# A fused attention and feed-forward kernel: constants and gate rows moved to ScalarE's DMA queue

**Trace summary.** How to read it: one execution, slowest core, us unless ns; L and a number is a source line. 1 busy time by engine, 2 the same in 40 slices (tenths; PEclk the granted TensorE clock), 3 DMA queues, 4 the chain that set the end, 5 groups by cost and what they waited for, 6 DMA issues and landing times.

```text
span 147.0 us, 2815 instructions; the slowest of 8 cores (143.9 to 147.0 us)
## 1 busy us (share of the span) xinstructions
PE 133.8 (91%) x961; PEld 122.3 (83%) x961; DVE 100.5 (68%) x349; ACT 97.1 (66%) x201; POOL 98.8 (67%) x102
## 2 busy tenths in 40 slices
PE   7977379989799999999999999999999999999950
PEld 5765268867579889999999999988989999999950
DVE  2993499699989489999564979600793508965563
ACT  4078249649569773689888777996526484967810
POOL 2455048905216997598899997999966755388071
PEclk9999978999999999999999999999999999999998
DMA  3784998000490000800600000000000000001032
GB/s 40 222 278 128 298 269 321 7 0 2 154 410 11 0 2 0 283 9 9 276 4 0 0 0 4 0 0 2 0 7 0 0 0 4 0 0 71 0 120 94
DMA packets 3855, 11.13 MB, mean 76 GB/s; under 512 B 641, under 2 KB 1410, under 8 KB 3074
## 3 DMA queue, kind: packets, MB, share of 16 engines
q1 hardware_dynamic: 3698, 10.83, 22.3%
q10 hardware_dynamic: 144, 0.13, 0.3%
HBM read 9.91 MB, written 1.05 MB: 75 GB/s over the span
## 4 chain that ended last, share of the span: by engine, by line
PE 76%; DMA 7%; DVE 5%; POOL 4%; ACT 3%; SPq 2%; issue 2%; DVEq 0%; ACTq 0%; POOLq 0%
PE ps_hid L567 9%; PE ps_hid L569 9%; PE ps_hid L568 9%; PE ps_acc L567 7%; PE ps_acc L568 7%; PE ps_acc L569 7%; DMA past<-x_past 4%; PE ps_gate L651 4%; PE ps_hid L711 3%; PE ps_T L601 3%; PE ps_out L670 3%; DMA gate_row_sb<-gate_row 2%; PE ps_gate L569 2%; PE ps_gate L567 2%; PE ps_gate L568 2%
## 5 line engine op out<-in xcount | busy, mean ns | idle before, releaser
L540 POOL TENSOR_TENSOR hid_lo<-past,hid_hi 128x512 fp32r<-128x512 f32 x30 | 40.6, 1358 | 18.6 <-ACT hid_hi L837 18.1
L1023 ACT ACTIVATE past<-ps_hid,cols_sb 128x256 f32<-128x256 f32 x46 | 19.2, 470 | 11.2 <-PE ps_hid L569 8.8
L837 ACT ACTIVATE hid_hi<-past 128x512 fp32r<-128x512 f32 x31 | 19.6, 632 | 1.0
L567 PE MATMUL ps_acc<-wdown_hi,hid_hi 128*128 128x256 f32 x64 | 18.5, 289 | 0.1
L567 PE MATMUL ps_hid<-x1T_hi,wup_hi 128*128 128x256 f32 x64 | 18.5, 290 | 0.0
L568 PE MATMUL ps_hid<-x1T_lo,wup_hi 128*128 128x256 f32 x64 | 18.0, 282 | 0.0
L569 PE MATMUL ps_hid<-x1T_hi,wup_lo 128*128 128x256 f32 x64 | 18.0, 282 | 0.0
L568 PE MATMUL ps_acc<-wdown_lo,hid_hi 128*128 128x256 f32 x64 | 17.9, 280 | 0.0
L569 PE MATMUL ps_acc<-wdown_hi,hid_lo 128*128 128x256 f32 x64 | 17.9, 280 | 0.0
L567 PEld LDWEIGHTS ps_acc<-wdown_hi,hid_hi 128*128 128x128 f32 x64 | 12.1, 188 | 0.3 <-POOL wdown_lo L512 0.3
L567 PEld LDWEIGHTS ps_hid<-x1T_hi,wup_hi 128*128 128x128 f32 x64 | 12.0, 188 | 0.3 <-issue 0.2
(11 more groups left out here) (262 smaller groups left out, 426.8 us busy)
## 6 DMA issues: line engine op xcount, KB each, us to landing
scales<-s SPq DMA_DIRECT2D x2, 1024.0 KB, 6.2
x_in<-x_own SPq DMA_DIRECT2D x4, 256.0 KB, 6.7
past<-x_past SPq DMA_DIRECT2D x2, 512.0 KB, 6.3
wup_raw<-w SPq DMA_DIRECT2D x1, 1024.0 KB, 9.0
wdown_raw<-w SPq DMA_DIRECT2D x1, 1024.0 KB, 12.2
wup_raw<-q SPq DMA_DIRECT2D x1, 1024.0 KB, 6.1
wdown_raw<-q SPq DMA_DIRECT2D x1, 1024.0 KB, 6.0
out<-rows_g SPq DMA_DIRECT2D x3, 256.0 KB, 2.6
```

The lines of the kernel that those rows point to most:

```text
L540: nc.gpsimd.tensor_tensor(low, plain, high.bitcast(F32), ALU.subtract).then_inc(low_done, 1)
L567: nc.tensor.matmul(dst, w_hi, a_hi, start=start, stop=False, **kw)
L837: return nc.scalar.activation(dst, src, ACT.Identity, scale=scale, bias=bias)
L1023: last = nc.scalar.activation(plain[:, h, :], hidden(q, h), ACT.Silu, bias=bias[:, m:m + 1])
```

**Starting point.**

| what | us |
|---|---|
| median of 3 runs | 149.07 (147.95 to 152.82) |
| the profiled execution, its own time | 149.04 |
| its span on core 5, the slowest | 147.0 |
| spans of the 8 cores | 143.9 to 147.0 |
| TensorE busy (share of the span) | 133.8 (91%) |
| VectorE, ScalarE, GpSimd busy | 100.5, 97.1, 98.8 |

**Task.**

```python
xn = layernorm(x) * n1_g + n1_b
beta = xn @ in_proj_w.T                       # 2K = 128 columns: real and imaginary
c[t] = sum over s <= t of (mag * exp(i*freq))**(t-s) * beta[s]
out = couple(c) @ out_proj_w.T
x = x + sigmoid(xn @ gate_w.T + gate_b) * out # gate_b: the gate's bias, one row
x = x + silu(layernorm2(x) @ mlp_w1.T + b1) @ mlp_w2.T + b2
# second block: layernorm, dequantised 256x1024 weights, silu, 1024x256 weights, residual
```

**Patch.** The constants (256 KB) are issued by ScalarE as its first instruction, ahead of its table load. The gate's three bf16 rows are moved in one transfer that ScalarE issues after `past_sums`; SyncE's wait for the split is gone, and its 17 loads follow each other without a wait, the second half of `past` now right behind `x:1`. TensorE waits for 16 in place of 48 on the rows' semaphore. In ScalarE's order of steps nothing else changes.

```diff
@@ -296,8 +296,8 @@
         LOADS = in_order("""
-            cols:0 x:0 gate_row:0 win:0 const:0 past:0 x:1 wgate:0 x:2 gate_rows:0 past:1 gain_rows:0 win_rows:0
-            w1:0 x:3 later_rows:0 coup:0 wout:0 w2:0""")
+            cols:0 x:0 gate_row:0 win:0 past:0 x:1 past:1 wgate:0 x:2 gain_rows:0 win_rows:0 w1:0 x:3
+            later_rows:0 coup:0 wout:0 w2:0""")
         TENSOR = in_order("""
             warm_in_gate:24 beta_bias:0 turn_x:0 gate_product:0 beta:0 turn_spiral:0 turn_spiral:1 turn_spiral:2
             turn_spiral:3 past_sum:0 spiral_total:0 past_sum:1 past_sum:2 past_sum:3 couple:0 turn_x:1
@@ the order of ScalarE @@
-            decay_tanh:0 half_angle_sine:0 sine:0 square_sine:0 past_sums:0 move_x:0 past_squares:0 norm_x:1
...
+            decay_tanh:0 half_angle_sine:0 sine:0 square_sine:0 past_sums:0 gate_rows:0 move_x:0 past_squares:0
+            norm_x:1 scale_spiral:0 gate_tanh:0 scale_spiral:1 scale_spiral:2 scale_spiral:3 high_wup:0
...
@@ -385,18 +385,13 @@
             def load(tile, tensor, landed):
                 sp.dma_start(tile, tensor).then_inc(landed, 16)
-            def gate_rows(_):
-                sp.wait_ge(gate_row_split, 4)
-                for part in range(3):
-                    load(gate_three[part:part + 1, :], gate_parts[:, part, :], gate_three_in)
-
             todo = dict(cols=lambda _: load(cols_sb[:, :], cols_d, cols_in),
                         gate_row=lambda _: load(gate_row[:, :], gate_row_d, gate_row_in),
-                        const=lambda _: load(const[:, :, :], const_d, const_in), x=load_x, past=load_past,
+                        x=load_x, past=load_past,
                         win=lambda _: load(win_raw, win_d, win_in),
                         wgate=lambda _: load(wgate_raw, wgate_d, wgate_in),
                         win_rows=lambda _: load(win_rows[:, :, :], win_rows_d, win_rows_in),
-                        gain_rows=lambda _: load(gain_rows[:, :], gain_rows_d, gain_rows_in), gate_rows=gate_rows,
+                        gain_rows=lambda _: load(gain_rows[:, :], gain_rows_d, gain_rows_in),
                         wout=lambda _: load(wout_raw[:, :], wout_d, wout_in),
                         coup=lambda _: load(coup[:, :], coup_d, coup_in),
                         w1=lambda _: load(wup_raw, w1_d, w1_in), w2=lambda _: load(wdown_raw, w2_d, w2_in),
@@ -650,7 +645,7 @@
                     for t in range(ST):
                         last = nc.tensor.matmul(ps_gate[:, t, :], xT[:, b, c, t * P:(t + 1) * P], wgate_raw[:, c, :],
                                                 start=(c == 0 and t == 0), stop=False, skip_group_check=True)
-                pe.wait_ge(gate_three_in, 48)
+                pe.wait_ge(gate_three_in, 16)
                 for t in range(ST):
                     last = nc.tensor.matmul(ps_gate[:, t, :], ones_three[:, :], gate_three[:, :], start=False, stop=True,
                                             skip_group_check=True)
@@ -837,8 +832,13 @@
                 return nc.scalar.activation(dst, src, ACT.Identity, scale=scale, bias=bias)
+            act.dma_start(const[:, :, :], const_d).then_inc(const_in, 16)
             act.wait_ge(pool_made, 6 + NCH)
             nc.scalar.activation(table_load, minus_half[:, 0:1], ACT.Silu)
+
+            def gate_rows(_):
+                act.wait_ge(gate_row_split, 4)
+                act.dma_start(gate_three[:, :], gate_parts[:, :, :]).then_inc(gate_three_in, 16)
             def decay_tanh(_):
                 act.wait_ge(cols_in, 16)
```

More of the change, by code:

```diff
@@ L322, in build @@
-            scale_z:0 activate:29 activate:30 activate:31 scale_z:1 scale_z:2""")
+            decay_tanh:0 half_angle_sine:0 sine:0 square_sine:0 past_sums:0 gate_rows:0 move_x:0 past_squares:0
+            norm_x:1 scale_spiral:0 gate_tanh:0 scale_spiral:1 scale_spiral:2 scale_spiral:3 high_wup:0
+            high_wup:1 centre_rows:0 move_x:1 copy_wout:0 norm_x:2 move_x:2 norm_x:3 gate_tanh:1 high_wdown:0
+            first_norm:0 gate_tanh:2 first_norm:1 plain_x1:0 high_x1:0 high_wdown:1 activate:0 activate:1
@@ new lines, in build @@
+            activate:2 move_x:3 activate:3 norm_x1:1 plain_x1:1 high_x1:1 norm_x1:2 activate:4 activate:5
+            activate:6 plain_x1:2 gate_tanh:3 high_x1:2 activate:7 high_ffn:0 high_ffn:1 activate:8 norm_y:0
+            activate:9 norm_x1:3 activate:10 plain_x1:3 high_x1:3 activate:11 activate:12 plain_y:0 high_ffn:2
+            high_y:0 activate:13 norm_y:1 activate:14 plain_y:1 high_y:1 activate:15 high_ffn:3 norm_y:2
+            activate:16 activate:17 plain_y:2 activate:18 high_y:2 activate:19 activate:20 activate:21
@@ L323, in build @@
+            activate:22 activate:23 activate:24 norm_y:3 activate:25 plain_y:3 high_y:3 move_last:0 activate:26
+            activate:27 activate:28 scale_z:0 activate:29 activate:30 activate:31 scale_z:1 scale_z:2""")
         VECTOR = in_order("""
@@ L1035, in scale_z @@
                 norm(rows_g[:, g, :, :], rows_g[:, g, :, :], st_z[g], z_scaled)
-            todo = dict(decay_tanh=decay_tanh, half_angle_sine=half_angle_sine, square_sine=square_sine, sine=sine,
+            todo = dict(decay_tanh=decay_tanh, gate_rows=gate_rows, half_angle_sine=half_angle_sine, square_sine=square_sine, sine=sine,
                         first_norm=first_norm, norm_x=norm_x, norm_y=norm_y, norm_x1=norm_x1, move_last=move_last, move_x=move_x,
```

**Outcome.** The kernel now needs 3.1% more time.

The changed kernel is slower. Its five runs have a median of 153.68 us (151.71 to 154.96) against 149.07 us (147.95 to 152.82); the ratio is 1.0311, 95% interval 1.0236 to 1.0386. In some executions the cores of one half of the chip show a lower granted clock and take longer, and every ratio of this document leaves such runs out.

What follows compares the result with a forecast made beforehand. It took the bound to be VectorE's wait for the second past half, issued late by SyncE. Sum: 3.3 - 0.6 + 0.4 = 3.1 us, 149.07 - 3.1 = 146.0 us, range 144.3 to 148.0.

Steps and rivals of the forecast that it cites:

- the earlier past: SyncE's second past half, issued at about 3.9 us, lands near 11.5 us, before VectorE needs it; core 5's 4.09 us wait goes.
- the path behind the wait: Chain from VectorE's past statistics through factor and scaled spiral to TensorE's first past sum; removing core 5's wait saves 4.09 us.
- the two issues and the constants, 0.6 us: ScalarE's gate-row issue ahead of its turned-x copy, plus constants competing with the first x rows, together cost 0.6 us.
- the clock, +0.4 us: TensorE's 3.1 us pause before the spiral products shrinks; a steadier granted clock gives back some 0.4 us.
- The gain that was left over: Without the past wait, core 5 ends near 142.9 us and core 7 near 143.7; the slowest core gains 3.3 us.
- The rival that was named: Constants and unbroken loads delay first x rows over 1 us, past lands hardly earlier: 150.0 us; chance of slower 0.04.

**Why the prediction was wrong.**

**The main cause.** The changed kernel takes 153.68 us, 3.1% more than before, because TensorE now waits for the gate's bias rows. ScalarE issues them at 11.0 to 12.3 us, where SyncE did at 6.8 to 8.9 us, and behind SyncE's unbroken loads they take 5.65 to 7.87 us to release TensorE, where they took 2.1 to 3.8 us to land (median of the three transfers). The ones product that reads them stands in TensorE's order ahead of beta, the turned spirals and the sum over the past rows, and starts at 17.1 to 19.9 us in place of 13.7 to 14.8 us. On three cores the products behind it then ran at the lower clock, so that the sum began 4.5 to 5.4 us after it where the other five took 2.8 us, and those three cores, with spans of 148.3 to 149.2 us against 144.6 to 145.5 us on the five, set the time of the profiled execution. With that wait alone taken away, the ones product reading zeros so that the bias is left out, the kernel took 148.94 us, ratio 1.0003 [0.9964, 1.0043]; with the rows alone back on SyncE's queue, issued at 7.1 to 8.4 us, 147.92 us, ratio 0.9938 [0.9896, 0.9980].

**What was right: the earlier past.** The prediction said that the second half of the past rows would land near 11.5 us, before VectorE needs it at about 12.5 us, and that VectorE's wait (4.09 us on core 5) would go. It went on all eight cores, and the statistics start at 12.5 to 13.7 us.

**The step that failed: the path behind the wait.** The prediction followed one chain, from VectorE's statistics to the first past sum on TensorE, and let it move up by the whole wait (4.09 us on core 5). The sum has a second input, TensorE's own order. Before, the beta product and the first turned spiral ended at 15.8 us on core 5, and the other turned spirals waited 3.1 us for VectorE. This was slack, and it was spent: after the change ScalarE, with the factors of the past rows at hand, stood idle 4.54 us on core 5 until TensorE's first turned spiral came at 21.4 us. The prediction priced the moved rows by ScalarE's time (0.6 us with the constants together) and put their landing at nothing; it cost a wait of 0.28 to 2.84 us on all eight cores.

**The term that was mis-sized: the two issues and the constants, 0.6 us.** The one issue of three rows occupied ScalarE for 1.14 to 1.28 us in place of the 0.6 us taken from SyncE's rate. The constants delayed the columns from 2.94 to 3.70 us on core 5, and with the issue ahead of it ScalarE's copy of turned x came 1.79 us later (12.92 against 11.13 us). TensorE's wait for the input weights, at most 0.79 us before, was 1.26 to 2.23 us on five cores, and the granted clock from 7.5 to 15 us was 0.54 to 0.77 on these five, where before it was 1.00 on all. With the constants alone put back that wait was at most 0.78 us, the clock 0.82 to 1.00, and the kernel took 150.48 us, ratio 1.0104 [0.9940, 1.0267], against 1.0311 for the whole change; with the rows back, putting back the constants as well changes the ratio only from 0.9938 to 0.9878, intervals that overlap. So one pair of kernels puts the constants' share of the time at 2% and the other at 0.6%; since the intervals overlap in both pairs, its size is not settled and may be near nothing.

**The term with the wrong sign: the clock, +0.4 us.** The prediction took the dip of before (0.7 and 0.8 in the slices from 18.4 to 25.7 us on core 5) as something that the shorter pause gives back. The pause of 3.1 us went, but the clock of these two slices fell from 0.77 to 0.64. TensorE now stood idle further ahead, for 2.00 us in place of 0.77 before the gate product; the granted clock from 14.7 to 22 us was 0.50 in place of 0.86, and the product took 3.75 us in place of 1.97. The page "TensorE: Matmul & The Clock Gate" of the Trainium skill says, in "What's actually happening", that the clock follows how busy the array has lately been, with 1.2 and 2.4 GHz as its two states; this case's trace agrees on the two levels, with 3.75 and 1.97 us for the same eight matmuls.

**The gain that was left over was too large as well.** The prediction took VectorE's whole wait off two cores and got 3.3 us. The trace of before allowed less on core 7, because there the turned spirals waited only 1.28 us for VectorE (start us, us, engine, line, operation, [idle before, releaser]):

```profile
17.08 0.68 PE L699 MATMUL ps_hid<-scanned,scales 128*128 128x128 f32 x4 [1.28 <-DVE scanned L1164]
```

By that row core 7 would still end near 146.1 - 1.28 = 144.8 us, 2.2 us below the 147.0 us of core 5 (an estimate). With both the constants and the gate rows back on SyncE's queue and only the past moved ahead, the kernel took 0.9878 [0.9815, 0.9941] of before, about 1.8 us less. In its profiled execution other loads then came late. On one core the gate product waited 2.59 us for wgate, which stands behind the past half, and ran at the lower clock (3.78 us); its first past sum started at 20.86 us where four others had 17.3 to 17.8 us. On the slowest core the sum started at 17.35 us, and TensorE later waited 3.24 us for the output weights. The slowest core sets the time, and it is another core once the wait for the past is gone.

**The rival that was named** had the constants and the unbroken loads delay the first rows of x and the past land hardly earlier, at 150.0 us. Its first half occurred in part (VectorE's early steps came 0.6 to 1.3 us later on core 5), its second did not. The loss came by a way that the prediction did not have.

**Why the rows landed late.** With SyncE held back until the rows had landed, and all else of the rows' path as in the change, they landed in 1.8 to 2.4 us. The page "DMA: Bandwidth & Descriptors" of the Trainium skill says, in "Issuing engines are not separate DMA queues", that transfers started by different engines run on the same 16 DMA engines and interleave, and that starting them from several engines saves only the time of issuing. The trace agrees: the rows alone in ScalarE's queue took up to 7.87 us while those engines were busy (DMA share 0.97 from 14.7 to 22 us on that core). Issued 4 us earlier in the same queue they still took some 7 us on one core, but no product waited, and the kernel, with the constants back as well, took 147.92 us, ratio 0.9976 [0.9932, 1.0020].

**What to carry to other kernels.**

A small transfer that is moved to another engine's queue still shares the DMA engines with all that is under way, so price it by when it lands, and not by what its issue costs. Look for the first instruction that reads it, and at what stands behind that instruction in its engine's order: here 1.5 KB held up the beta product, the turned spirals and the past sum. Take a wait away on paper only as far as the second input of its consumer allows, on every core, and ask whether the change opens a pause on TensorE that lowers its clock.

**What the runs showed of the hardware.**

- A transfer of 1.5 KB took 1.8 to 2.4 us from issue to landing with the later loads held back, and 5.5 to 7.9 us with about 3 MB of loads under way on the other queue (an estimate: 5.3 MB issued by 11 us, 2.3 MB moved by the page's GB/s row).
- The issue of one transfer with three rows took ScalarE 1.13 to 1.28 us; three issues of one row took SyncE 1.81 to 1.85 us together.
- Pauses of about the same length had different ends: ahead of the gate product 2.10 us of idle time on one core was followed by 1.97 us for it, and 2.00 to 2.23 us on others by 3.75 us. With the rows alone back on SyncE's queue 0.90 us of idle time was followed by 3.51 to 3.56 us on three cores. Which of the two comes is not explained by these runs.
- From the first past sum to the end the eight cores agree within 0.4 us after the change (124.6 to 125.0 us), whatever the clock did before it. Where a later load came late this does not hold: with both parts back one core took 129.25 us, the others 124.6 to 125.9 us.
